# A fused four-layer cross-attention kernel: VectorE's odd-octet maxima ahead of the add, and TensorE's output projection ahead of the second context product

## What was changed

Two orders change, and no instruction is added or removed. On VectorE, in the odd half of a narrow job whose predecessor is not wide, `add_input`, `mean_out` and `narrow_queries` come behind both sides of `scores_out` and no longer ahead of them. On TensorE, in the even half of a narrow job followed by a narrow one, the second context product (where FILLS has two) comes behind `narrow_queries` and `output_projection`; the first stays ahead of them.

```diff
--- before.py
+++ after.py
@@ -623,19 +623,27 @@
                                                          in1=x[:, b, :], op0=ALU.add, op1=ALU.add)
                 ins.then_inc(y_read, 1)
 
-            def half(n, h):
-                o = 2 * n + h
+            def values_bank_out(n, h):
+
                 if h == 1 and n >= 2:
                     add_input(n - 2)
                 if h == 1 and is_narrow(n + 1):
                     mean_out(n + 1)
                     narrow_queries(n + 1)
+
+            def half(n, h):
+                o = 2 * n + h
+                scores_first = is_narrow(n) and h == 1 and not is_wide(n - 1)
+                if not scores_first:
+                    values_bank_out(n, h)
                 if valid(o):
                     scores_out(o, 0)
                 if valid(o - 1):
                     inverse_sums(o - 1, 1)
                 if valid(o):
                     scores_out(o, 1)
+                if scores_first:
+                    values_bank_out(n, h)
                 if valid(o - 3) and (h == 0 or is_wide(n - 1)):
                     outputs_out((o - 3) // 2, (o - 3) % 2)
                 if valid(o - 2):
@@ -894,7 +902,9 @@
                     transpose_probs(o - 2)
                 if valid(o - 3) and is_narrow((o - 3) // 2):
                     weighted_values((o - 3) // 2, (o - 3) % 2)
-                for name, bank in FILLS.get(o, []):
+                names = [name for name, bank in FILLS.get(o, [])]
+                behind = names[1:] if h == 0 and is_narrow(n) and is_narrow(n + 1) else []
+                for name in names[:len(names) - len(behind)]:
                     project_context(name)
                 if is_wide(n + 1):
                     queries(n + 1, h)
@@ -902,6 +912,8 @@
                     narrow_queries(n + 1)
                 if h == 0 and n >= 2:
                     output_projection(n - 2)
+                for name in behind:
+                    project_context(name)
 
             def warm_up(count, bank=pt_ps[0]):
```

## What the kernel has to compute

```python
# narrow, layers 0 and 3
inv = rsqrt(mean(x * x, -1) + eps)
q = ((x * inv) * norm_w) @ wq            # 16 heads of 8
k, v = cond @ wk, cond @ wv              # 4 key/value heads of 8
attn = softmax(einsum('btgrd,bsgd->bgrts', qg, k) / sqrt(8))
x = x + einsum('bgrts,bsgd->btgrd', attn, v) @ wo
# wide, layers 1 and 2
q, k, v = x @ Wq, cond @ Wk, cond @ Wv   # 16 heads of 64
probs = softmax(q @ k.T / 8 + col_bias)
x = x + (probs @ v) @ Wo + bo
```

## Where the time went without the edit

| | |
|---|---|
| median of 3 runs | 386.55 us (386.39 to 388.3) |
| the profiled execution, its own time | 386.16 us |
| its span in the trace | 383.8 us |
| busy: TensorE (PE) | 354.8 us, 92% |
| busy: weight load (PEld) | 307.9 us, 80% |
| busy: ScalarE (ACT) | 280.3 us, 73% |
| busy: VectorE (DVE) | 248.0 us, 65% |
| busy: GpSimd (POOL) | 179.0 us, 47% |

### Profiler output for the unedited kernel

One profiled execution on the slowest core, in us unless ns is written; L12 is line 12 of the kernel. 1 busy time (PEld: TensorE's weight loads), 2 busy tenths in 40 slices (PEclk: granted clock), 3 DMA queues, 4 the chain that ended last, 5 costly groups with the idle time before them and its releaser, 6 DMA issues.

```text
span 383.8 us, 10546 instructions
## 1 busy us (share of the span) xinstructions
PE 354.8 (92%) x3560; PEld 307.9 (80%) x3560; DVE 248.0 (65%) x1384; ACT 280.3 (73%) x1176; POOL 179.0 (47%) x206
## 2 busy tenths in 40 slices
PE   7787799999999999989889999999999999979775
PEld 7576589899998998779767767888999899858564
DVE  2899763736547547676666667656656866778882
ACT  3998987765576557565889988887658666557892
POOL 3686652633233234543566665334224344446661
PEclk9999999999999999999999999999999999999999
DMA  7952000000000000000000000000000000000000
GB/s 230 408 165 91 1 3 2 2 3 0 3 2 3 2 0 3 2 3 0 9 7 5 7 10 2 1 3 2 2 2 3 3 2 1 2 3 0 9 9 14
DMA packets 4883, 9.71 MB, mean 25 GB/s; under 512 B 608, under 2 KB 3296, under 8 KB 4576
## 3 DMA queue, kind: packets, MB, share of 16 engines
q1 hardware_dynamic: 4400, 8.65, 6.4%
q10 hardware_dynamic: 432, 0.40, 0.4%
HBM read 8.53 MB, written 0.52 MB: 24 GB/s over the span
## 4 chain that ended last, share of the span: by engine, by line
PE 78%; DVE 15%; issue 3%; ACT 2%; DMA 1%; SPq 0%; DVEq 0%; POOL 0%; POOLq 0%
PE pt_ps L824 12%; DVE probs L594 9%; PE scores_ps L811 9%; PE v_ps L876 8%; PE v_ps L858 8%; PE q_ps L763 7%; PE fill_ps L677 5%; PE fill_ps L678 5%; PE fill_ps L679 5%; PE v_ps L846 4%; PE scores_ps L794 3%; PE scores_ps L677 3%; PE scores_ps L679 2%; PE scores_ps L678 2%; ACT probs L474 2%
## 5 line engine op out<-in xcount | busy, mean ns | idle before, releaser
L474 ACT ACTIVATE probs<-probs,negmax 128x128 f32<-128x128 f32 x512 | 198.5, 390 | 81.4 <-DVE negmax L594 81.1
L375 POOL TENSOR_TENSOR probs<-probs,inv 128x512 f32<-128x512 f32 x128 | 135.7, 1063 | 190.3 <-DVE inv L601 190.0
L474 ACT ACTIVATION_READ_ACCUMULATOR probs<-probs,negmax 128x1 f32 x512 | 96.5, 188 | 0.0
L594 DVE CUSTOM_DVE_ANT_0 probs<-scores_ps,col_bias 128x128 f32<-128x128 f32 x256 | 58.2, 284 | 39.6 <-PE scores_ps L811 39.6
L824 PE MATMUL pt_ps<-smalls,probs 128*128 128x128 f32 x512 | 69.0, 278 | 0.6 <-DVE probsT L605 0.6
L824 PEld LDWEIGHTS pt_ps<-smalls,probs 128*128 128x128 f32 x512 | 55.7, 141 | 13.8 <-issue 12.8
L605 DVE COPY probsT<-pt_ps 128x512 f32<-128x512 f32 x96 | 62.8, 682 | 1.0 <-PE pt_ps L824 1.0
L594 DVE CUSTOM_DVE_ANT_0 probs<-scores_ps,no_bias,inv_rms 128x128 f32<-128x128 f32 x128 | 36.7, 344 | 11.3 <-PE scores_ps L794 11.3
L594 DVE DVE_READ_ACCUMULATOR2_ANT negmax<- 128x1 f32 x512 | 42.6, 83 | 0.0
L811 PE MATMUL scores_ps<-kT,qT 64*128 64x128 f32 x512 | 37.2, 285 | 0.0
L858 PE MATMUL v_ps<-probsT,v 128*64 128x128 f32 x512 | 35.0, 279 | 2.0 <-DVE rms L571 1.9
(11 more groups left out here) (145 smaller groups left out, 635.0 us busy)
## 6 DMA issues: line engine op xcount, KB each, us to landing
kT<-in_kv_w SPq DMA_DIRECT2D x6, 512.0 KB, 6.6
w_qo<-in_qo_w SPq DMA_DIRECT2D x2, 1024.0 KB, 8.3
v<-in_ctxT SPq DMA_DIRECT2D x4, 256.0 KB, 9.4
v<-in_kv_w SPq DMA_DIRECT2D x2, 512.0 KB, 11.0
outT<-x SPq DMA_DIRECT2D x8, 64.0 KB, 1.6
x<-in_xT SPq DMA_DIRECT2D x1, 384.0 KB, 8.0
oT<-in_narrow_kv ACTq DMA_DIRECT2D x1, 320.0 KB, 4.2
wn<-in_narrow_w SPq DMA_DIRECT2D x2, 64.0 KB, 5.3
```

Source lines behind the costliest of these rows:

```text
L375: nc.gpsimd.tensor_tensor(p4, p4, inv[:, o % 2, side, :].unsqueeze(2).broadcast_to([P, 4, S]), ALU.mult,).then_inc(probs_made[side], 1)
L474: last = nc.scalar.activation(e, e, ACT.Exp, scale=-1.0, bias=negmax[:, o % 2, side, q:q + 1], accum_out=rowsum[:, o % 2, side, q:q + 1])
L594: last = nc.vector.tensor_tensor_reduce(out=probs[:, o % PROBS_RING, side, cols], in0=banks[bank][:, cols], in1=bias, scale=scale, scalar= ...
```

## A guess before measuring

The prediction took a loop through TensorE and VectorE to bound the kernel where the change acts. Gains of 5.4 us (middle), 0.8 (start) and 1.6 (end) sum to 7.8: 386.55 - 7.8 = 378.8, given as 379 us, range 375.5 to 383.5.

## Timing with the edit

Change in run time: -3.0%.

The changed kernel took 375.57 us (median of 4 runs, 374.98 to 376.83) against 387.12 us for the kernel before in the same comparison (386.39 to 388.3): a ratio of 0.9703, 95% interval 0.9666 to 0.9741, so 11.5 us or 3.0% faster. The profiled executions' spans are 383.8 and 373.0 us, 10.8 us apart. The medians are 0.7 us further apart than that: the profiled execution of the kernel before (386.16 us) is about 1 us under its median, that of the kernel after (375.58 us) is at its median.

The account below looks back on a forecast made before the run.

Parts of the forecast that it names:

- The cause: Middle narrow stretch: a loop through TensorE and VectorE binds; maxima need nothing of the add and can start about 2 us sooner.
- The moved context product: Reaches ScalarE about 1 us later, but ahead of exponentials that until now waited longer for their maxima; charged nothing.
- The floor of a job: Middle: TensorE busy 9.11 us of 10.05, ScalarE 8.69; no job under about 9.15, so 0.9 us for each of six.
- the row that was summed: TensorE's wait ahead of narrow scores: 6.4 us over six middle jobs, 3.1 at the start, 2.9 at the end.
- The strongest way to the other side: Add and queries stand behind VectorE's wait for exponentials; 14 jobs lose up to 0.3 us each, 390 us; slower: chance 0.04.
- The end: End of the kernel: 1.6 us taken as gain, of 2.9 us of TensorE's wait ahead of narrow scores.
- The start: Start of the kernel: VectorE and ScalarE busy 26 us of 28, leaving perhaps 0.8 us of the 3.1 us wait.

## Looking back

### Why the prediction was right in direction and range, and short in size

The forecast was 379 us within 375.5 to 383.5 and faster; the time was 375.57, just inside the low edge, 11.5 us under before where 7.8 were summed up. By the traces the gain is 10.8 us: 8.9 in the middle, 2.15 at the end, and the start 0.2 longer. The other 0.7 us of the medians is in no trace.

**The cause was named rightly.** The kernel was held in its narrow jobs by a loop: TensorE made two context products and then a job's output, VectorE waited for that output to add it to x, and only behind the add took the maxima that free the banks for TensorE's next scores. The main cause of the gain is that TensorE's stall ahead of those scores, 0.90 to 1.60 us in each of six middle jobs, is gone. With VectorE's new order alone the kernel took 376.09 us, 10.4 of the 10.8 us by span. The Trainium skill, in "PSUM — Partial Sum Buffer", section "Engine vs sequencer instructions", says that the queues of ScalarE, VectorE and GpSimd are strictly first in, first out. The trace agrees: maxima whose scores lay ready stood 2.43 us behind an add that was not ready.

**The moved context product was charged nothing and credited nothing; it is a second way to the same gain.** With TensorE's order alone the kernel took 378.95 us, 7.5 us by span. It makes the output one product sooner (1.4 us), which is more than most of the middle stalls. In the middle the two orders give 7.7 and 7.8 us alone and 8.9 together, so they overlap almost wholly. What only TensorE's order brings is the 0.97 us wait for the mean in job 12, which stayed with VectorE's order alone. What only VectorE's order brings is the end and, in the middle, the 0.59 us wait for the bank of a context product behind job 19's scores, which stayed with TensorE's order alone.

**The floor of a job was about right, the stalls were under-counted: this is the step that failed.** The prediction said that TensorE, busy 9.11 us of a job, and ScalarE, busy 8.69, allow no less than 9.15 us, and took 0.9 us for each of six jobs, 5.4 us. Jobs did come down from 10.05 to 9.09 us, with TensorE at work in all of 36.26 us over four of them. But the 0.9 was read from one job with a small stall and multiplied. The timeline of the kernel before, from job 12 to the product behind job 19's scores, has these stalls of TensorE (in brackets), and one more of 1.60 us ahead of the scores at 193.30 us:

```profile
168.85 1.09 PE L858 MATMUL v_ps<-probsT,v 128*64 128x128 f32 x16 [0.97 <-DVE rms L571]
183.27 0.70 PE L794 MATMUL scores_ps<-kd,qn 32*128 32x512 f32 x2 [1.14 <-DVE negmax L594]
203.32 0.70 PE L794 MATMUL scores_ps<-kd,qn 32*128 32x512 f32 x2 [0.91 <-DVE negmax L594]
213.37 0.70 PE L794 MATMUL scores_ps<-kd,qn 32*128 32x512 f32 x2 [0.94 <-DVE negmax L594]
223.44 0.70 PE L794 MATMUL scores_ps<-kd,qn 32*128 32x512 f32 x2 [0.94 <-DVE negmax L594]
233.47 0.70 PE L794 MATMUL scores_ps<-kd,qn 32*128 32x512 f32 x2 [0.90 <-DVE negmax L594]
242.25 0.39 PE L677 MATMUL fill_ps<-c_hi,w_hi 128*128 128x256 f32 x1 [0.59 <-DVE negmax L594]
```

They sum to 8.0 us, and in the changed kernel none is left; the middle became 8.9 us shorter. The other 0.9 us is spread over these jobs, 0.02 to 0.3 us each, and what it is stays open. The job whose stall was 1.60 us made a narrow context product, and so had less TensorE work: it fell from 10.03 to 8.38 us, a floor far under 9.15. And the waits for the mean (0.97 us) and for the bank of a context product (0.59 us) were not in the row that was summed.

**The limit that counts is TensorE.** ScalarE was busy 35.44 of those 36.26 us and could have been the one. With 0.30 us of ScalarE work added to each of eight jobs the kernel took 375.52 us, unchanged. With 1.35 us of TensorE work added to each, it took 386.83 us, all of it in the time. The strongest way to the other side, VectorE waiting for exponentials between its two sides of maxima, did come about (9.2 us of such waits in the middle). It cost nothing there, as VectorE is busy only 6.76 us of 9.09. What it was priced at, 14 jobs of 0.3 us, comes to 390.8 us, not the 390 given.

**The end was sized at 1.6 us and gave 2.15.** Of 2.9 us of stalls, 0.80 stayed, now as a wait for the queries, which stand behind the maxima.

**The start was sized at 0.8 us and gave at most 0.4.** To the add of job 3 it took 71.96 us before and 72.19 after, and counted from the first scores 62.68 and 62.25. Four runs with VectorE's new order and nothing else added in the start lie at 71.4 to 73.3, so no gain stands clear of the scatter. VectorE is the full engine there: busy 12.36 of 13.09 us between job 2's and job 3's scores. One stall of TensorE fell from 0.87 to 0.18 us at 27 us and one of 0.91 us at 39 us went, but the one between them rose from 1.72 to 2.44 us. Behind that longer one the clock fell, which no step of the prediction had; the numbers stand in the section on the hardware.

### What to carry to other kernels

Where an engine's queue holds an operation that isn't ready ahead of one that is, and another engine waits for the second, swap them, or make the first one's input sooner; either removes the same stall, so the two don't add up. For the size, list every stall of the bounding engine in the stretch from the timeline and sum those, then check the floor job by job: of the 8.9 us of the middle, that sum missed 0.9, one row of the waits 2.5, and one job's stall times the number of jobs 3.5. In a stretch where the engine you reorder is itself full, expect little: here 0.4 us at most.

### What the runs showed of the hardware

The granted TensorE clock can fall behind a stall of about 2 us in a busy kernel. In the changed kernel TensorE stood still for 2.44 us (timeline), did 1.9 us of small work, and then ran at half clock (windows: 36.00 to 37.27 us, and the same engine from 34.57 to 38.77):

```profile
32.69 0.30 PE L685 MATMUL scores_ps<-wn_hi,c_hi 128*128 128x64 f32 x1 [2.44 <-DVE negmax L594]
...
36.00:37.27 1.27, 1.27 (x4) 0.88 (x3) 1.27 (x8) 1.27 (x4) 1.21 (x2) 0.50 0.00 0
...
34.57:38.77 4.20, 4.20 (x19) 3.51 (x18) 4.20 (x23) 4.14 (x16) 3.83 (x4) 0.59 0.01 4
```

A granted clock of 0.50 is the lower level, 1.2 GHz, and 0.59 is a mix of both. TensorE's busy time from job 2's scores to job 3's was 10.65 us and not 9.11, 1.5 us more for the same work. In the kernel before the stall at this place was 1.72 us and the clock stayed at 1.00:

```profile
32.19 0.30 PE L677 MATMUL scores_ps<-wn_hi,c_hi 128*128 128x64 f32 x1 [1.72 <-DVE negmax L594]
```

The length of the stall alone doesn't decide. With TensorE's order alone it was 2.22 us here and the clock stayed, while in the run with TensorE work added (in later jobs, so the same start as the changed kernel's) it was 2.17 us and the clock fell to 0.50. And with TensorE's order alone the clock was 0.50 from the end of an earlier stall of 1.39 us, at 15.54 us (first row below), where in the changed kernel, with a stall of 1.39 us at the same place, it stayed at 1.00 (second row).

```profile
15.54:18.39 2.85, 2.85 (x12) 2.63 (x12) 2.48 (x19) 2.65 (x10) 2.23 (x4) 0.50 0.99 401
```

```profile
14.00:20.00 6.00, 3.66 (x28) 2.52 (x27) 5.70 (x25) 6.00 (x28) 4.86 (x5) 1.00 1.03 400
```

It also differs between executions of one kernel. The mean granted clock of the traced execution of the kernel before is 0.999, but 24 others, measured beside the experiments, lie at 0.987 to 0.996, with spans of 384.0 to 388.4 us; four of the changed kernel lie at 0.989 to 1.000. So the clock falls somewhere in most of these executions, of either kernel. The four traces with VectorE's new order and nothing put into this stall all show the fall behind it, and the other three don't; that the new order causes it is likely by this, and not shown.

The Trainium skill, in "TensorE: Matmul & The Clock Gate", Part 1, says that the clock takes two levels only and follows how busy TensorE has lately been. The rows of this stretch agree with both: 0.50 and 1.00, the former only behind a stall. With matmuls put into the stall the clock stayed at 1.00, and job 3's scores came 1.03 us sooner behind job 2's; VectorE, the full engine there, took 0.84 us of that back at the next stall.
